# Expert stage of a top-p mixture kernel: order of scatters, gathers, copies and transposes, and how the units of an expert are coded

## The edit

On GpSimd a unit first scatters the unit before, and then gathers for the unit two ahead. On VectorE the copy of the gather's indices moves from the start of a unit to its end, and the split of the next weights and the list are spread over three fixed units. On ScalarE the copy of the row weights (`wcol`), which the gather waits for, moves behind the second tanh and `xh`, and the three weight casts come one to a fixed unit. On TensorE the transposes of the next unit's rows come behind the second gate and up half instead of ahead of it. Each expert has three fixed units, then five straight copies of the unit nested in tests on its count, then inside all of these a loop of two runs of four for what is left.

```diff
--- before.py
+++ after.py
@@ -18,8 +18,9 @@
 UNIT = 256
 UT = UNIT // P
 UNITS = TOKENS // UNIT
-FIXED = 2
-RUN = 7
+FIXED = 3
+NESTED = 5
+RUN = 4
 ROW = D + EXPERTS
 LISTED = (EXPERTS * UNITS + UNITS + 2) * UT
 MID = TOKENS // 2
@@ -305,11 +306,16 @@
                          n if more else None, front)
                 here = eng.value_load(counts[0:1, bass.ds(e, 1)], min_val=FIXED, max_val=UNITS)
 
-                with eng.Fori(0, (UNITS - FIXED) // RUN) as run:
-                    with eng.If(run * RUN + FIXED < here):
-                        with eng.Fori(0, RUN) as k:
-                            with eng.If(run * RUN + (k + FIXED) < here):
-                                unit(Unit(front + (run * RUN + (k + FIXED))), e, e, par_e, par_e, None, front)
+                with ExitStack() as deeper:
+                    for n in range(FIXED, FIXED + NESTED):
+                        deeper.enter_context(eng.If(here > n))
+                        unit(Unit(front + n), e, e, par_e, par_e, None, front)
+                    rest = FIXED + NESTED
+                    with eng.Fori(0, (UNITS - rest) // RUN) as run:
+                        with eng.If(run * RUN + rest < here):
+                            with eng.Fori(0, RUN) as k:
+                                with eng.If(run * RUN + (k + rest) < here):
+                                    unit(Unit(front + (run * RUN + (k + rest))), e, e, par_e, par_e, None, front)
 
             expert(0, 0, 0)
             with eng.Fori(0, EXPERTS // 2 - 1) as q:
@@ -456,9 +462,9 @@
                                                  y[:, s, :], None, compute_op=ALU.add).then_inc(added, 16)
 
             def unit(u, e, e_before, wp, wp_before, spare, front):
-                gather(u.ahead(2))
                 if not u.first(1):
                     add_rows(u.back(1))
+                gather(u.ahead(2))
 
             gather(Unit(0))
             gather(Unit(1))
@@ -626,14 +632,14 @@
                 leading_inner(u, 0)
                 if not u.first(1):
                     weigh(u.back(1), e_before)
-                row_weights(u.ahead(1))
-                if spare is not None:
-                    split_weights(e + 1, 1 - wp, (0,) if spare == 0 else (2,), free)
+                if spare == 0:
+                    split_weights(e + 1, 1 - wp, (0,), free)
                 half_tanh(u, 1)
                 leading_rows(u.ahead(1))
+                row_weights(u.ahead(1))
                 leading_inner(u, 1)
-                if spare == 0:
-                    split_weights(e + 1, 1 - wp, (1,), free)
+                if spare is not None and spare > 0:
+                    split_weights(e + 1, 1 - wp, (spare,), free)
 
             act.wait_ge(route, ROUTE_STEPS)
             leading_rows(Unit(0))
@@ -960,23 +966,25 @@
                                   ALU.subtract).then_inc(h_lo_done, 1)
 
             def unit(u, e, e_before, wp, wp_before, spare, front):
-                indices(u.ahead(2))
                 gated(u, 0)
                 rest_inner(u, 0)
                 if spare == 0:
                     low_places(e + 2, wp)
                 if spare == 1:
-                    rest_weights(ve, e + 1, 1 - wp, (1,))
+                    rest_weights(ve, e + 1, 1 - wp, (0,))
+                if spare == 2:
+                    fill_list(e + 2, wp, in_front(ve, e + 2))
                 gated(u, 1)
                 rest_rows(u.ahead(1))
                 rest_inner(u, 1)
+                indices(u.ahead(2))
                 if spare == 0:
                     tile_places(e + 2, wp)
                     numbers_there(e + 2, wp)
-                    rest_weights(ve, e + 1, 1 - wp, (0,))
                 if spare == 1:
+                    rest_weights(ve, e + 1, 1 - wp, (1,))
+                if spare == 2:
                     rest_weights(ve, e + 1, 1 - wp, (2,))
-                    fill_list(e + 2, wp, in_front(ve, e + 2))
 
             def first_list(e):
                 low_places(e, e)
@@ -1193,8 +1201,8 @@
                 gate_up(u, wp, 0)
                 if not u.first(1):
                     down(u.back(1), wp_before, 1)
+                gate_up(u, wp, 1)
                 transpose_rows(u.ahead(1))
-                gate_up(u, wp, 1)
                 down(u, wp, 0)
                 if spare == 1:
                     make_list(e + 2, wp)
```

## The program it belongs to

```python
probs = softmax(x @ router_w.T)
w = top_p_weights(probs, 0.9)
for e in range(8):
    g = silu(x @ gate_w[e].T)
    u = x @ up_w[e].T
    y = g * u @ down_w[e].T
    out = out + y * w[:, e:e + 1]
```

## Baseline

| | |
|---|---|
| time, median of 3 runs | 1056.19 us (1053.71 to 1056.7) |
| profiled execution | 1055.9 us, span 1054.1 us |
| granted TensorE clock, mean | 0.942 of full speed |
| PE (TensorE matmul) busy | 853.6 us, 81% |
| DVE (VectorE) busy | 695.0 us, 66% |
| POOL (GpSimd) busy | 506.2 us, 48% |
| ACT (ScalarE) busy | 396.1 us, 38% |
| PE busy from 600 to 700 us | 87.86 us, clock 0.97 |

### One profiled run, no edit

The page is one execution under the profiler, slowest core; times in us unless marked ns, Lnnn a source line. Parts: engine busy times, 40 slices in busy tenths (PEclk is TensorE's granted clock), DMA queues, the critical chain, the costliest instruction groups (busy, mean ns, idle before and its releaser), DMA issues.

```text
span 1054.1 us, 21314 instructions
## 1 busy us (share of the span) xinstructions
PE 853.6 (81%) x6600; PEld 707.0 (67%) x6601; DVE 695.0 (66%) x1307; ACT 396.1 (38%) x910; POOL 506.2 (48%) x468
## 2 busy tenths in 40 slices
PE   2788899899999888616889888898898888797992
PEld 1455555555555555305889888788888878797982
DVE  4688899999999998495546446347447436463451
ACT  1244444444444444212334334334344334343431
POOL 1365566555655566132344445345445434544453
PEclk9999999999999999657998899999999989988997
DMA  7011111111111111231422432432423423223232
GB/s 228 10 21 31 31 30 30 32 33 40 30 30 30 30 30 37 67 108 32 101 48 45 105 45 52 101 50 51 105 45 52 104 45 100 51 41 50 42 55 36
DMA packets 74583, 58.10 MB, mean 55 GB/s; under 512 B 44200, under 2 KB 69816, under 8 KB 73528
## 3 DMA queue, kind: packets, MB, share of 16 engines
q0 software_dynamic: 18624, 26.11, 15.1%
q1 hardware_dynamic: 51064, 26.85, 8.8%
q10 hardware_dynamic: 4864, 4.75, 1.4%
HBM read 36.05 MB, written 21.64 MB: 55 GB/s over the span
## 4 chain that ended last, share of the span: by engine, by line
DMA 18%; issue 12%; PE 10%; POOL 3%; DVE 3%; ACT 3%; POOLq 1%; ACTq 1%; DVEq 0%
DMA out<-y,idx_s 14%; DMA gat<-rows,idx_g 4%; PE b_down L1187 2%; POOL gat L444 2%; PE b_gate L1175 2%; POOL out L455 1%; PE b_up L1175 1%; PE b_up L1170 1%; PE b_up L1169 1%; PE b_gate L1169 1%; DVE hf L953 1%; DVE sg L947 1%; PE b_gate L1170 1%; ACT wcol L594 1%; ACT y L620 1%
## 5 line engine op out<-in xcount | busy, mean ns | idle before, releaser
L444 POOL DMA_INDIRECT gat<-rows,idx_g x100 | 103.8, 1038 | 289.4 <-ACT wcol L594 243.8
L455 POOL DMA_INDIRECT out<-y,idx_s x96 | 159.4, 1660 | 33.2 <-issue 21.6
L415 POOL TENSOR_TENSOR kbd<-kt,hmask 128x1024 f32<-128x1024 f32 x64 | 122.1, 1929 | 71.9 <-ACT kt L519 71.9
L947 DVE SCALAR_TENSOR_TENSOR sg<-th,b_gate 128x512 f32<-128x512 f32 x96 | 66.0, 687 | 126.7 <-ACT th L601 126.4
L1187 PE MATMUL b_down<-w_hi,h_hi 128*128 128x256 f32 x384 | 113.2, 295 | 34.9 <-ACT y L620 32.0
L1169 PE MATMUL b_gate<-xh,w_hi 128*128 128x256 f32 x384 | 110.9, 309 | 30.6 <-issue 24.3
L609 ACT CAST h_hi<-hf 128x512 fp32r<-128x512 f32 x96 | 59.5, 620 | 161.4 <-DVE hf L953 161.3
L1187 PE MATMUL b_down<-w_hi,h_lo 128*128 128x256 f32 x384 | 110.6, 288 | 0.0
L1187 PE MATMUL b_down<-w_lo,h_hi 128*128 128x256 f32 x384 | 110.5, 288 | 0.0
L1170 PE MATMUL b_gate<-xh,w_lo 128*128 128x256 f32 x384 | 104.4, 291 | 0.0
L1187 PEld LDWEIGHTS b_down<-w_hi,h_hi 128*128 128x128 f32 x384 | 75.3, 196 | 40.6 <-issue 40.5
(11 more groups left out here) (163 smaller groups left out, 2086.7 us busy)
## 6 DMA issues: line engine op xcount, KB each, us to landing
w_raw<-w_ffn SPq DMA_DIRECT2D x8, 1536.0 KB, 7.5
rows<-x1n SPq DMA_DIRECT2D x32, 128.0 KB, 1.8
out<-acc SPq DMA_DIRECT2D x32, 128.0 KB, 1.8
cm<-ctx_t SPq DMA_DIRECT2D x64, 48.0 KB, 1.9
acc<-x ACTq DMA_DIRECT2D x1, 2048.0 KB, 12.4
gat<-rows,idx_g POOLq DMA_INDIRECT x100
acc<-x ACTq DMA_DIRECT2D x1, 1536.0 KB, 6.9
out<-y,idx_s POOLq DMA_INDIRECT x96, 3.8
```

Of the source, the lines that this page charges most:

```text
L415: l = nc.gpsimd.tensor_tensor(kbd[p][:, b], kt[p][:, :, b, :].unsqueeze(2).broadcast_to([P, KD, HG, KEYS]), hmask[:].unsqueeze(1).unsqueez ...
L444: nc.gpsimd.indirect_dma_start(gat[:, s, :], None, rows, bass.IndirectOffsetOnAxis(idx_g[:, s:s + 1], 0)).then_inc(gathered, 16)
L455: nc.gpsimd.indirect_dma_start(out, bass.IndirectOffsetOnAxis(idx_s[:, s:s + 1], 0), y[:, s, :], None, compute_op=ALU.add).then_inc(added, 16)
L947: dve.scalar_tensor_tensor(sg[half][:], th[half][:], 1.0, gate, ALU.add, ALU.mult).then_inc(sg_done, 1)
```

## Measured

Faster: a run takes 3.9% less time than it did.

The changed kernel takes 1015.32 us (median of 4 runs, 1010.55 to 1018.49) against 1056.22 us before: a ratio of 0.9614, with a 95% interval of 0.957 to 0.9657. It is faster by 41 us. The profiled execution has a span of 1015.1 us, 39.0 us less than before, at a mean granted clock of 0.938 against 0.942. The two kernels do the same up to the first unit of the expert stage, whose transposes start at 481.46 us before and at 482.28 us after; the difference lies behind it.

A forecast was written before the change was run, and what follows sets the result against it. The prediction took a ring through ScalarE and GpSimd's gathers and scatters to bound expert-stage units, with TensorE setting the pace after the change. Gains of 45 + 11 - 4 = 52 us gave 1004 us, range 978 to 1030 us.

The forecast's parts named there:

- a ring of ScalarE, gathers, scatters and the wait for their landing: Expert stage: row-weight copy releases gathers, scatters queue behind on GpSimd, ScalarE idles until they land; 10.41 us a later unit.
- the swap of scatters and gathers: GpSimd, expert stage: scatters first take the gathers, 2.6 us a unit, out of the ring, which then needs under 8 us.
- the late transposes: TensorE, expert stage: later transposes still leave the down half of 1.44 us to hide the new xh and xl behind.
- The unit: Later expert-stage unit: 72 matmuls, 8.64 us, plus about 0.5 us of transposes; 9.4 to 9.5 us was taken.
- 48 times one figure: Expert stage: a gain of about 0.95 us on each of 48 units, 45 us in all.
- 52 us of gain: Whole kernel: 45 us from units plus 11 us from waits for issue, less 4 us for added code.
- Waits for issue: TensorE as an expert ends: 23.2 us in seven waits from skipped loop tests, replaced by one jump; half, 11 us, gained.
- 4 us for more code: Whole kernel: 4 us subtracted from the gain for the added code.
- part of the waits for y would stay: TensorE: part of 28.5 us of waits for y stays, since the weight load still runs against a scatter.
- The spread of the weight work: Expert stage: spreading the weight work brings a few us and new waits take them back.
- The strongest slower case: Straight copies fetched anew cost TensorE 3 us each; about 24 units lose 72 us against 56 us gained, about 1072 us; slower 0.08.

## Looking back

### Why the prediction was right in the outcome and partly wrong in its steps

The forecast was 1004 us, faster; measured were 1015.32 us against 1056.22 us. The range of 978 to 1030 us held it. Between the two profiled executions lie 39.0 us, of which the rows of TensorE give 36.5 (waits from 480 us on): 32.0 us less of waits for y, 14.4 us less of waits for the rest parts and the gating, 14.7 us less of busy time, against 17.9 us more of waits for gathered rows and 6.7 us more for issue.

**What set the pace.** The prediction said that a unit of the expert stage was paced by a ring of ScalarE, gathers, scatters and the wait for their landing, 10.4 us, and not by TensorE. That was right. With the change TensorE is busy for 8.97 us of 8.97 us in a later unit, and its waits for the result y, 32.0 us from 480 us on, are gone.

**What broke the ring.** The main cause of the measured gain is three moves together: scatters ahead of gathers, the copy of the gather's indices from the start to the end of a unit, and the transposes behind the second gate and up half. With these three alone in the kernel before it took 1002.08 us, 0.9444 of before, and a later unit 8.97 us. The prediction credited the swap of scatters and gathers and said that the ring then needs under 8 us. That step failed: TensorE set the pace only with the other two moves beside the swap. With the swap alone the kernel took 1135.33 us, 7% slower than before, since each unit's index copy stands first in VectorE's program, waits there for the gather to land, and holds the gating, y, the scatters and the next gather behind it, a ring of 12.2 to 12.7 us. With swap and late transposes, but the index copy early, it took 1142.69 us (one run) and 12.6 us a unit. With swap and late index copy, but the transposes early (in the changed kernel), it took 1102.08 us and 10.7 us a unit. The swap is needed as well: the changed kernel with the gathers first again took 1199.09 us (one run). The prediction did not price the index copy, and treated the late transposes as harmless rather than as needed.

**The unit.** It was put at 9.4 to 9.5 us, as 72 matmuls and the transposes at a clock spread evenly over the stage. Measured are 8.97 us, as most later units run at clock 1.00. The lost clock sits in single units, behind some of the waits. The gain is 1.4 us in a later unit, but the first units of an expert, with a list (10.0 us) or a weight load (11.3 to 13.1 us), gain otherwise, so that 48 times one figure was no fair sum either. That the sum still came near, 52 us of gain against 41 us, owes something to luck: the gain of a unit was put too low, and the costs of issue and of late gathers too low as well.

**Waits for issue.** The forecast had them fall by 11 us, as the loop's skipped tests at an expert's end would give way to one jump, and added 4 us for more code. They rose: from 27.1 us (24.3 and 2.8) to 33.8 us (29.5 and 4.3), from 480 us on and without the 2.7 us that both have at the first list. The two jumps back to the start of the loop over pairs of experts waited for 2.73 and 3.55 us before and for 8.11 and 7.76 us after, 9.6 us more, and the units that held them ran at a mean clock of 0.82 and 0.74 after. All other waits for issue fell, but by 2.9 us and not by 11, from 20.8 to 17.9 us. With one nested unit per expert in place of five the changed kernel took 1002.09 us, 13 us less in the median. Its profiled execution is 17.7 us shorter, with 7.6 us less of waits for issue and 7.9 us less of TensorE's busy time at a better mean clock. So four of the five straight copies alone cost about 13 us, where the prediction had 4 us for all of the added code. What the runs bear out is that the amount of code matters at the jump back. The Trainium skill, page "Runtime: NRT & Kernel Launch", section "Instruction fetch mechanics", says that instructions come in blocks of 16 KiB and that a taken branch to code outside the present blocks must wait for a fetch. The trace agrees on the size: 0.92 MB in 56 packets of instructions, 16.4 KB each, with five nested units, and 25 such packets with one, 16 before. That a given wait is such a fetch is not shown by itself; the waits at the jump back grow with the packets.

**The weight load.** The forecast was that part of the waits for y would stay, since the load of the next weights runs against a scatter. They left, and the collision moved to the gather: waits for gathered rows rose from 6.3 to 24.2 us, 17.9 us more, mostly in the units that hold the weight load. The spread of the weight work over three fixed units was expected to gain and lose the same. Beside the three moves alone the whole change has 9.6 us more of these waits (24.2 against 14.6 us), 6.4 us more for issue (33.8 against 27.4 us) and 3.0 us more busy time, less 4.5 us of waits for the rest parts and the gating: 14.5 of the 14.9 us between the two spans. With one nested unit in place of five the whole change took 1002.09 us, the same as the three moves alone, so the spread and the later copy of the row weights together gave nothing that shows; neither was run by itself.

The strongest slower case, that each straight copy would cost TensorE 3 us of fetching, did not come: forward through straight code the units run back to back at 8.97 us, and TensorE waits for issue only where an expert ends and the code jumps.

### What to carry to other kernels

Where single buffers tie several engines into a ring, draw every ring with each engine's program order in it, also the small copies: a small copy of indices that waits for a DMA holds all that stands behind it on its engine. Moving one member can close another ring that is longer, as the 1135.33 us of the swap alone against 1002.08 us with two small moves beside it show, so price such moves together. Straight copies of a large body inside an outer loop are paid for at the jump back, and often also in the clock behind it: here four copies too many cost 13 us.

### What the runs showed of the hardware

A jump back over more code made TensorE wait longer: 2.73 and 3.55 us in the kernel before and 2.10 and 2.93 us with the three moves alone, both with two straight units per expert, 6.0 and 6.6 us with four, 8.11 and 7.76 us with eight.

A wait can cost more than its own length, but not always. In the changed kernel waits of 2.12, 2.24, 3.11 and 3.39 us for gathered rows were each followed by a unit of 10.48 or 10.49 us at a mean clock of 0.84, 1.5 us more than at full clock, and a wait of 2.23 us by one of 8.98 us at 1.00.

Indirect gathers that shared the DMA engines with a load of 1.5 MB landed 6.6 to 7.2 us after their issue, where the median is 2.8 us, and held TensorE for up to 3.5 us.
